# Attention block with latent keys: the column-tiled matmuls gathered into fewer runs, and the opening's splitting re-shared

## The edit

The slots at which a batch's key blocks are multiplied with the latents are gathered: groups 0, 2 and 3 have all four blocks at one slot (10, 35, 49), group 1 its first at 17 and the other three at 29; the ones of a group are made at the slot where the next group's blocks are multiplied, those of group 3 together with those of group 2. GpSimd's adds, VectorE's inversion and spreading, and most other slots move too. In the last batch GpSimd makes the adds of groups 0 and 1, VectorE those of groups 2 and 3. In the opening the folded query weights are made in two halves, without the tile `w_query`; in round -1 ScalarE copies the projections of the second batch out of PSUM and GpSimd makes their low parts from the copies; and TensorE makes matmuls there whose results nothing reads (`keep_awake`).

```diff
...
-WEIGH_AT = [[9, 9, 9, 13], [17, 21, 21, 21], [32, 34, 34, 34], [47, 50, 50, 50]]
-ONES_AT = [21, 34, 50, 50]
-LAST_WEIGH_AT = [[12, 17, 17, 17], [31, 31, 31, 31], [37, 37, 37, 37], [44, 49, 52, 65]]
-LAST_ONES_AT = [31, 40, 44, 46]
...
+WEIGH_AT = [[10, 10, 10, 10], [17, 29, 29, 29], [35, 35, 35, 35], [49, 49, 49, 49]]
+ONES_AT = [29, 35, 49, 49]
+LAST_WEIGH_AT = [[10, 13, 13, 14], [21, 21, 25, 31], [33, 40, 40, 40], [42, 51, 52, 52]]
+LAST_ONES_AT = [33, 40, 52, 54]
...
-READ_AT = [16, 30, 37, 50]
...
+READ_AT = [14, 29, 37, 52]
...
-INVERT_AT = 6
-SPREAD_AT = [8, 9, 14, 18]
...
+INVERT_AT = 5
+SPREAD_AT = [6, 7, 8, 10]
...
-SCALE_AT = [14, 15, 22, 22]
-ADD_AT = [[7, 9, 19], [27, 30, 30], [41, 41, 44], [45, 46, 48]]
...
+SCALE_AT = [14, 14, 16, 17]
+ADD_AT = [[25, 25, 25], [25, 28, 29], [30, 33, 34], [40, 51, 54]]
...
-LAST_ADD_AT = [[19, 19, 22], [24, 24, 24], [30, 30, 32], [32, 41, 41]]
-BUSY = [1, 6, 9, 1]
...
+LAST_ADD_AT = [[10, 22, 22], [22, 24, 25], [28, 29, 34], [40, 40, 42]]
+AWAKE = 8
+BUSY = [1, 6, 0, 1]
...
+POOL_GROUPS = 2
...
+def add_at(b, g, j):
+    return (LAST_ADD_AT if b == B - 1 else ADD_AT)[g][j - 1]
...
+        early = totals[0][:].rearrange("p e q -> p (e q)")
+        x_copy, keys_copy = early[:, 0:L], early[LD:2 * LD, L:2 * L]
...
+        product_banks = [(y_bank, den_bank), ring[0:2]]
...
+        def low_by_pool(t):
+            return t == -1
...
+                def take_low(n):
+                    pool.wait_ge(f_free, F_UNITS + n + 3)
+                    if n > 0:
+                        pool.wait_ge(low_made, n)
+                    if n == 0:
+                        pool.wait_ge(xh_made, 2)
+                        nc.gpsimd.tensor_tensor(x_low[:], x_copy, x_high[:].bitcast(F32), ALU.subtract).then_inc(low_made, 1)
+                    elif n == 1:
+                        pool.wait_ge(kh_made, 2)
+                        low = keys_staged[LD:2 * LD, :]
+                        nc.gpsimd.tensor_tensor(low, keys_copy, low.bitcast(F32), ALU.subtract).then_inc(low_made, 1)
+                    else:
+                        g = n - 2
+                        pool.wait_ge(qh_made, G + g + 1)
+                        nc.gpsimd.tensor_tensor(q_low[:, g // 2, :, g % 2, :], y_sb[:, g].rearrange("p (w q) -> p w q", q=HALF_TILE),
+                                                q_high[:, g // 2, :, g % 2, :].bitcast(F32), ALU.subtract).then_inc(low_made, 1)
...
-                            for turn, at in enumerate(ADD_AT[g]):
-                                if there and t + off < B - 1 and at == u - SCORES * off:
-                                    add_probs(off, g, turn + 1)
+                            for j in range(1, TT):
+                                if there and (t + off < B - 1 or g < POOL_GROUPS) and u - SCORES * off == add_at(t + off, g, j):
+                                    add_probs(off, g, j)
...
+                            nc.scalar.activation(x_copy, front_bank(t, n)[:], ACT.Copy).then_inc(f_free, 1)
...
+                            nc.scalar.activation(y_sb[:, g], front_bank(t, n)[:], ACT.Copy).then_inc(f_free, 1)
...
+            def transpose_weights(half):
                 pe.wait_ge(w_loaded, 2 * DMA)
-                for j in range(H // 2):
-                    nc.tensor.transpose(ring[j // 4][:, (j % 4) * P:(j % 4 + 1) * P], wq_in[:, j * P:(j + 1) * P], identity[:])
-                    last = nc.tensor.transpose(ring[2][:, j * LD:(j + 1) * LD], wk_in[:, j * P:(j + 1) * P], identity[0:LD, 0:LD])
+                q_bank, k_bank = (ring[0], ring[2]) if half == 0 else (ring[1], score0)
+                for n in range(HG):
...
-            def query_products():
-                pe.wait_ge(w_act, 1)
-                for j in range(H // 2):
+            def query_products(half):
+                pe.wait_ge(w_act, half + 1)
+                for n in range(HG):
                     for odd in range(2):
                         rows = slice(odd * HD, (odd + 1) * HD)
-                        last = nc.tensor.matmul(ring[odd][:, j * LD:(j + 1) * LD], wq_t[rows, j, :], wk_t[rows, j, :],
-                                                start=True, stop=True)
+                        last = nc.tensor.matmul(product_banks[half][odd][:, n * LD:(n + 1) * LD], wq_t[rows, half * HG + n, :],
+                                                wk_t[rows, half * HG + n, :], start=True, stop=True)
...
+                        pe.wait_ge(w_dve, 6 + (u - QUERY_UNIT) // 2)
...
+                def keep_awake(n):
+                    for _ in range(n):
+                        nc.tensor.matmul(score0[:, 0:P], identity[:], identity[:], start=True, stop=True)
...
+                                if t == -1:
+                                    keep_awake(1)
...
+                        if t == -1 and u == front_at[0]:
+                            pe.wait_ge(f_free, LATENT_UNIT)
+                            keep_awake(AWAKE)
...
-            def keep_queries():
-                dve.wait_ge(w_pe, 5)
+            def keep_queries(half):
+                dve.wait_ge(w_pe, 6 + half)
+                js = slice(half * HG, (half + 1) * HG)
+                of = [bank[:, 0:HG * LD].rearrange("p (j c) -> p j c", c=LD) for bank in product_banks[half]]
                 for odd in range(2):
-                    ins = nc.vector.tensor_scalar(w_query[:, :, odd, :],
-                                                  ring[odd][:, 0:H // 2 * LD].rearrange("p (j c) -> p j c", c=LD),
-                                                  HD ** -0.5, None, ALU.mult)
-                link(ins)
-                link(nc.vector.tensor_copy(query_high[:], w_query[:]))
-                nc.vector.tensor_tensor(query_low[:], w_query[:], query_high[:].bitcast(F32),
-                                        ALU.subtract).then_inc(w_dve, 1)
+                    last = nc.vector.tensor_scalar(query_high[:, js, odd, :], of[odd], HD ** -0.5, None, ALU.mult)
+                link(last)
+                for odd in range(2):
+                    last = nc.vector.scalar_tensor_tensor(query_low[:, js, odd, :], of[odd], HD ** -0.5,
+                                                          query_high[:, js, odd, :].bitcast(F32), ALU.mult, ALU.subtract)
+                last.then_inc(w_dve, 1)
...
-                        wait_batch(dve, den_done, t, off, G, max(g - 1, 0))
-                    else:
-                        wait_batch(dve, added, t, off, G * GROUP_ADDS, g * GROUP_ADDS + j - 1)
+                        wait_batch(dve, den_done, t, off, G, g - 1)
+                    wait_batch(dve, added, t, off, G * GROUP_ADDS, g * GROUP_ADDS + j - 1)
...
```

More of the change, by code:

```diff
@@ L144 @@
-READ_AT = [16, 30, 37, 50]
-SUM_AT = 4
-STATS_AT = 6
-LOW_AT = [14, 17, 21, 31, 34, 39]
+FRONT_ACT_AT = [2, 4, 13, 16, 18, 28, 32, 35, 38]
+NORM_AT = [9, 10, 10, 10]
+TAIL_ACT_AT = 41
+READ_AT = [14, 29, 37, 52]
+SUM_AT = 5
+STATS_AT = 5
+LOW_AT = [14, 17, 19, 28, 32, 36]
 TAIL_SUM_AT = 27
-TAIL_STATS_AT = 28
+TAIL_STATS_AT = 27
 OUT_AT = 43
-NEXT_STATS_AT = 21
-INVERT_AT = 6
-SPREAD_AT = [8, 9, 14, 18]
-SCALE_AT = [14, 15, 22, 22]
-ADD_AT = [[7, 9, 19], [27, 30, 30], [41, 41, 44], [45, 46, 48]]
@@ L179 @@
-BUSY = [1, 6, 9, 1]
+NEXT_STATS_AT = 17
+INVERT_AT = 5
+SPREAD_AT = [6, 7, 8, 10]
+SCALE_AT = [14, 14, 16, 17]
+ADD_AT = [[25, 25, 25], [25, 28, 29], [30, 33, 34], [40, 51, 54]]
+FIRST_RSTD_AT = 37
+RSTD_AT = 13
+TAIL_RSTD_AT = 33
+BIAS_AT = 3
+TAIL_BIAS_AT = 28
+OPENING_FRONT_AT = [0, 2, 6, 13, 18, 19, 27, 36, 41]
+OPENING_FRONT_ACT_AT = [0, 9, 22, 30, 32, 35, 37, 40, 41]
+OPENING_NORM_AT = [8, 12, 13, 14]
+OPENING_VALUES_AT = 3
+OPENING_KEEP_AT = 4
+OPENING_SUM_AT = 1
+OPENING_STATS_AT = 3
+OPENING_LOW_AT = [25, 26, 27, 30, 37, 38]
@@ L180 @@
+OPENING_NEXT_STATS_AT = 24
+OPENING_FIRST_RSTD_AT = 40
+OPENING_RSTD_AT = 7
+OPENING_BIAS_AT = 4
+LAST_ADD_AT = [[10, 22, 22], [22, 24, 25], [28, 29, 34], [40, 40, 42]]
+AWAKE = 8
+BUSY = [1, 6, 0, 1]
 WIDE_FROM = GROUP_SCORES
 GROUP_ADDS = TT - 1
+POOL_GROUPS = 2
 def max_at(b):
@@ L321, in macaron_block @@
         kh_made = sem("kh_made")
+        low_made = sem("low_made")
         x1_saved = [sem("x1_saved0"), sem("x1_saved1")]
@@ L600, in scale_y @@
                     nc.gpsimd.tensor_tensor(y_norm[:, g, :], y_sb[:, g, :], y_norm[:, g, :], ALU.mult).then_inc(y_normed, 1)
+                def take_low(n):
[14 more added lines that the diff above has]
+                                                q_high[:, g // 2, :, g % 2, :].bitcast(F32), ALU.subtract).then_inc(low_made, 1)
                 for u in range(SCORES):
+                    for n, at in enumerate(OPENING_LOW_AT):
+                        if low_by_pool(t) and u == at:
+                            take_low(n)
                     if is_first(t) and u == 0:
@@ L719, in front_copy @@
                         if is_first(t):
-                            mask_queries(0, EARLY_MASKS)
-                            keep_transposed()
```

(34 more changed lines are left out.)

74 lines of the change are left out of this document (32 added, 42 removed).

## What the kernel has to compute

```python
x = x + 0.5 * ffn(layernorm(x))
x = x + attn(layernorm(x))
x = x + 0.5 * ffn(layernorm(x))

# ffn: w quantised to int4 (scale = max|w| / 7), plus a low-rank part
y = x @ w_int4 + bias + (x @ a) @ b               # 128x128, rank 16
# attn: keys and values come from a latent of 32 numbers
q = einsum('bld,dhk->blhk', x, Wq)                # 16 heads of 64
latent = einsum('bld,dc->blc', x, Wkv_down)       # 32
k = einsum('blc,chk->blhk', latent, Wk_up)
v = einsum('blc,chk->blhk', latent, Wv_up)
p = softmax(where(causal, q @ k / 8, -big))
out = einsum('bqhd,hdo->bqo', p @ v, Wout)
```

## Where the time went without the edit

| | before |
|---|---|
| time, median of 3 (us) | 799.28 (798.09 to 802.14) |
| profiled execution (us) / its span | 799.71 / 797.5 |
| granted TensorE clock, mean | 0.988 |
| busy over the span: TensorE / VectorE / ScalarE / GpSimd (us) | 764.4 / 637.3 / 509.3 / 628.1 |
| busy from 240 to 360 us, the same engines (us of 120) | 119.79 / 102.94 / 81.07 / 106.04 |
| busy from 60 to 80 us (us of 20), clock 0.83 | 18.07 / 17.20 / 10.49 / 6.32 |
| GpSimd's add over 128x1536 (`add_probs`, j = 1) | x60, 3478 ns each |
| GpSimd's adds over 128x1024 and less | x120, 1835 ns each |
| GpSimd's scaling, 128x512 | x60, 1328 ns each |
| VectorE's low parts, 128x512 | x64, 684 ns each |
| TensorE's longest wait from 0 to 80 us behind `query_low` (its weight load) | 4.0 |

### One profiled run, no edit

How to read it: one execution, slowest core, us unless ns; L and a number is a source line. 1 busy time by engine, 2 the same in 40 slices (tenths; PEclk the granted TensorE clock), 3 DMA queues, 4 the chain that set the end, 5 groups by cost and what they waited for, 6 DMA issues and landing times.

```text
span 797.5 us, 20469 instructions
## 1 busy us (share of the span) xinstructions
PE 764.4 (96%) x7520; PEld 587.4 (74%) x7520; DVE 637.3 (80%) x1988; ACT 509.3 (64%) x993; POOL 628.1 (79%) x436
## 2 busy tenths in 40 slices
PE   5689999999999999999999999999999999999897
PEld 3556778778787777778787877878777877857576
DVE  3488878797878878897888879887888888876765
ACT  4365766667657666766757666776767666755660
POOL 4503879888998989888998989889898988878712
PEclk9988999999999999999999999999999999999999
DMA  4457272553627164453616264363626254360101
GB/s 115 95 124 174 53 158 72 120 128 81 162 49 161 46 147 101 107 143 81 154 41 157 65 140 108 89 160 74 148 50 154 72 125 112 81 141 2 29 2 41
DMA packets 81123, 80.97 MB, mean 102 GB/s; under 512 B 16048, under 2 KB 68544, under 8 KB 81024
## 3 DMA queue, kind: packets, MB, share of 16 engines
q1 hardware_dynamic: 80464, 78.47, 42.3%
q10 hardware_dynamic: 560, 1.20, 0.6%
HBM read 9.90 MB, written 8.39 MB: 23 GB/s over the span
## 4 chain that ended last, share of the span: by engine, by line
PE 85%; DVE 6%; SPq 2%; POOL 2%; ACT 2%; issue 2%; DMA 1%; ACTq 0%; DVEq 0%; POOLq 0%
PE bank L868 17%; PE bank L903 15%; PE bank L843 14%; PE bank L839 8%; PE bank L852 8%; PE bank L985 8%; PE bank L941 2%; PE bank L929 2%; SPq L398 2%; PE bank L943 2%; PE bank L942 2%; PE bank L932 2%; PE bank L1001 2%; DVE strip_max L1127 1%; PE bank L946 1%
## 5 line engine op out<-in xcount | busy, mean ns | idle before, releaser
L1127 DVE TENSOR_REDUCE strip_max<-bank 128x8 f32<-128x512 f32 (+1 forms) x384 | 254.2, 683 | 49.2 <-PE bank L903 48.5
L697 ACT ACTIVATE later_probs<-bank 128x512 f32<-128x512 f32 x384 | 216.3, 600 | 67.6 <-PE bank L843 41.9
L697 ACT ACTIVATE first_probs<-bank 128x384 f32<-128x384 f32 (+1 forms) x320 | 157.4, 512 | 139.7 <-PE bank L843 73.8
L593 POOL TENSOR_TENSOR totals<-totals,later_probs 128x1024 f32<-128x1024 f32 x120 | 220.2, 1835 | 11.5
L593 POOL TENSOR_TENSOR totals<-first_probs,later_probs 128x1536 f32<-128x1536 f32 x60 | 208.7, 3478 | 23.0 <-ACT later_probs L697 23.0
L903 PE MATMUL bank<-keys,q_stack 118*128 118x512 f32 (+7 forms) x1024 | 214.9, 304 | 3.0 <-DVE maxima L1127 1.2
L903 PEld LDWEIGHTS bank<-keys,q_stack 118*128 118x128 f32 x1024 | 177.7, 192 | 18.3 <-DVE strip_max L1127 3.7
L843 PE MATMUL bank<-q_stack,keys 119*128 119x384 f32 (+1 forms) x448 | 186.1, 424 | 2.8 <-ACT later_probs L697 1.7
L1127 DVE TENSOR_REDUCE maxima<-bank 128x1 f32<-128x512 f32 (+1 forms) x192 | 128.1, 681 | 3.9 <-PE bank L903 3.9
L843 PEld LDWEIGHTS bank<-q_stack,keys 119*128 119x128 f32 x448 | 83.6, 190 | 45.6 <-ACT first_probs L697 16.2
L839 PE MATMUL bank<-q_stack,keys 119*128 119x256 f32 x512 | 113.8, 304 | 0.9 <-DMA q_stack<-max_t 0.7
(11 more groups left out here) (144 smaller groups left out, 889.9 us busy)
## 6 DMA issues: line engine op xcount, KB each, us to landing
q_stack<-q_high SPq DMA_DIRECT2D x252, 128.0 KB, 2.4
q_stack<-q_low SPq DMA_DIRECT2D x128, 128.0 KB, 2.4
x_in<-in_L_attn_x_bld_dram SPq DMA_DIRECT2D x16, 256.0 KB, 3.5
out_dram<-x SPq DMA_DIRECT2D x16, 256.0 KB, 3.5
x_back<-out_dram SPq DMA_DIRECT2D x16, 256.0 KB, 3.1
out_dram<-x2b SPq DMA_DIRECT2D x16, 256.0 KB, 2.3
keys<-keys_staged SPq DMA_DIRECT2D x16, 192.0 KB, 2.9
keys<-keys_staged SPq DMA_DIRECT2D x32, 96.0 KB, 2.8
```

The lines of the kernel that those rows point to most:

```text
L593: nc.gpsimd.tensor_tensor(total, first_probs[g % 2][:, :, P:] if j == 1 else total, probs_of(g, j)[:], ALU.add).then_inc(added, 1)
L697: nc.scalar.activation(out, score_bank(t, u)[:, 0:heads * cols].rearrange("p (e q) -> p e q", e=heads), ACT.Exp).then_inc(exp_done, 1)
L1127: nc.vector.tensor_reduce(out, bank[:].rearrange("q (b k) -> q b k", k=strip), AX.X, ALU.max).then_inc(a_free, 1)
```

## Measured

New time over old: 0.9881, so faster.

| | before | after |
|---|---|---|
| time, median (us) | 799.3 (798.09 to 802.14, 4 runs) | 789.42 (788.73 to 793.21, 4 runs) |
| ratio, 95% interval | | 0.9881 (0.984 to 0.9922) |
| profiled execution's span (us) | 797.5 | 787.8 |
| granted TensorE clock, mean | 0.988 | 0.999 |
| most rounds of the steady stretch take (us) | 45.10 | 45.47 |

The kernel is 9.9 us faster. But the last row says that the steady rounds, where a gain of 12 us was forecast, became longer. The time has to be cut up before the gain can be placed. Two marks serve: the transpose of the maxima of the first half of batch 1 and that of batch 14, 13 rounds apart, both read from TensorE's timeline of one profiled execution of each kernel.

A forecast was written before the change was run, and what follows sets the result against it. The prediction took TensorE's own stream to set the time in the steady stretch, with VectorE nearer the limit in the opening. It summed 799.3 - 12 (steady) - 3.5 (opening) = 783.8, so 784 us, range 776 to 793.

The forecast's parts named there:

- three steps: Steady rounds: 11 to 13 us kept off; opening: 3 to 4 us off; last batch: 0.7 us more.
- Three visits fewer, 15 batches: Steady rounds: TensorE enters column-tiled work (latents, ones) at five slots a batch, not eight; 15 us off, 11 to 13 kept.
- The price: TensorE's stream: entering and leaving column-tiled work (latents and ones) once costs 0.33 to 0.35 us.
- The count: Steady rounds: TensorE enters column-tiled work at eight slots a batch before, five after; three fewer.
- The place: Steady rounds: TensorE, busy 119.79 of 120 us, sets the time; what counts is time taken from its own stream.
- longer visits starve VectorE and GpSimd: Steady rounds: their work for a batch stays as long, so only 11 to 13 of 15 us are kept.
- The opening gives 3 to 4 us.: Opening: six low parts leave VectorE (4 us), idle matmuls may hold the clock, halved query weights shorten one 4 us wait.
- the clock's: Opening: the idle matmuls may hold up TensorE's clock, 0.90 from 40 to 60 us; no size of its own.
- the 4 us counted: Opening: six low parts of about 0.68 us each leave VectorE, which is nearer the limit there.
- The last batch has two visits more, 0.7 us.: Last batch: TensorE enters column-tiled work two times more, costing 0.7 us.
- The way to the other side: Each batch: GpSimd's late adds delay ones and exponentials about 1.5 us, 22 in all; 806 us; slower by over 0.5%: 0.05.

## Review

### Why the prediction was right in its time and wrong in its steps

The forecast was 784 us, range 776 to 793; measured were 789.42 us. The time lies in the range and on the right side by luck: two of its three steps had the wrong sign, and their errors cancel in the main (the steady rounds +5.7 us where -12 was forecast, the opening -7.0 for -3.5, the closing -8.3 for +0.7, which the sum left out). (The marks are the transposes of the maxima of the first half of a batch: the opening ends at that of batch 1, the closing begins at that of batch 14, and 13 rounds lie between.) The main cause of the measured gain is what changed in the opening and in the last batch: -7.0 us and -8.3 us between the profiles of the two kernels, against +5.7 us in the steady rounds.

**"Three visits fewer, 15 batches: 15 us off the path, of which 11 to 13 stay." Wrong: the steady rounds got longer, 45.10 to 45.47 us.** With the steady slot lists of before put back into the changed kernel, the round fell to 45.12 us and the time to 786.03 us. By those profiles the new steady lists cost 5.2 us in the 13 rounds and 2.4 us ahead of them, and give 3.7 us back in the last rounds. The loss ahead is no scatter of the opening: from batch 0's mark to batch 1's it took 37.5 us in both profiles of the changed kernel with the steady lists of before, and 40.7 to 41.4 us in five with the new ones. Three things failed in the step.

- The price was right. One more lone visit in the kernel before lengthened its round by 0.34 us, where 0.33 to 0.35 had been read.
- The count was wrong. The price sits at the edges of a stretch of float32 matmuls, whichever they are, and not at the column tiling alone: in the starts of the timeline a score takes 0.08 us more behind an output projection (128x128, not tiled) too. In a round of before, three of the visits stood beside another float32 piece (two maxima transposes and an output projection) and shared its edges; after, one does. So the stretches of float32 in a round go from 16 to 15, not down by three, and their time, summed from start to next start and averaged over ten rounds, from 19.74 to 19.26 us: 0.5 us saved, not 1.0. (A stretch here is a row of float32 matmuls that nothing single-pass interrupts.) The page "TensorEngine Tiling (Array Packing)" of the Trainium skill says under "Key Properties" that a change of tiling mode drains TensorE. The visits' edges fit that, but the 0.08 us behind the untiled projection show that it is not the whole price here.
- The place was taken for indifferent. The rest of the round, the single-pass matmuls with their waits, went from 25.41 to 26.37 us, 0.96 us more for the same work (0.82 us where only rounds of the usual length are counted, the rest from a few longer ones). Of it, 0.34 us are the score behind group 3's run waiting for ScalarE; not all of the rest was traced to a wait. The forecast looked at TensorE's 119.79 busy us of 120 and took the stream as a sum. It is full, in part at least, because visits stand where another engine's round trip would show. Joined in the kernel before, where the round is 45.10 us, one visit fewer made it 45.37 us and four fewer 47.55 us, with waits at the emptied slots (0.19 us in the first; 0.62, 0.41 and 0.19 us in the second). Moving the changed kernel's last run from slot 49 to 50, with VectorE's inversion a slot later, gave a 2.24 us wait for VectorE's reductions and rounds of 48.3 to 50.0 us.

The forecast kept 2 to 4 us back for "longer visits starve VectorE and GpSimd". That was the right direction with the wrong mechanism: splitting the run left the wait for ScalarE behind it where it was, 0.35 us. That wait comes at scores that follow each other with nothing but a transpose between them; with the run moved to stand behind the transpose it was gone.

**"The opening gives 3 to 4 us." Right in kind, half in size: 7.0 us.** The 7.0 us hold 2.4 us of loss by the new steady lists, which work in it already; with the steady lists of before put back the opening mark came 9.4 us earlier than in the kernel before (87.5 us against 96.9). The term that was mis-sized is the clock's: it was only mentioned. Without the unread matmuls the clock from 40 to 60 us fell from 1.00 to 0.76, the opening mark came 4.2 us later and the time rose by 6.1 us. With the low parts back on VectorE the opening mark came 4.6 us later, close to the 4 us counted. Both sizes are uncertain by 2 to 3 us: in versions of the changed kernel with the same opening code the mark lay between 89.9 and 93.2 us. The two don't add up to 7.0 us: each holds with the other in place. In the kernel before the unread matmuls alone gave 2.5 us, but there the clock stayed at 0.91 from 20 to 60 us, and the profile has the shorter time in the closing and not in the opening. What halving the query weights gave was not run alone (TensorE's longest wait behind `query_low` went from 4.0 to 0.6 us), nor what the opening's own slot lists gave, nearly all of which changed; so how the opening's gain is shared out stays open in part.

**"The last batch has two visits more, 0.7 us." Wrong sign: the closing is 8.3 us shorter.** The forecast counted TensorE's visits only, where TensorE has room: from the mark of batch 14 to the end it was busy for 105.1 of 114.5 us. With the last batch's lists of before, all its adds on VectorE and nine unread matmuls ahead of the last second feed-forward put back, the closing took 111.1 us instead of 106.0, so 5.1 us come from those together, a part of them perhaps from the clock (0.79 instead of 1.00 from 751 to 759 us). With the steady lists of before it took 109.7 us, so some 3.7 us come from the changed steady lists working in the last rounds. The 8.3 us themselves are uncertain: the kernel before with unread matmuls in its opening, and the same closing code, closed in 111.6 us instead of 114.3.

**The way to the other side, GpSimd's adds coming late, 806 us:** it didn't come; in the stretch from 100 to 700 us TensorE waits for no add.

### What to carry to other kernels

An engine that is busy all the time in a pipeline tuned slot by slot isn't bound by the sum of its work: each piece may be covering another engine's latency, and to take it out or shift it by one slot can cost several times its price (a visit is worth 0.33 us a round; a run moved by one slot, with the inversion behind it, lost 3.4 us). Before counting a saving, look at what will stand between the dependent pieces at the place that is emptied. And cut a whole kernel's time into opening, steady rounds and closing before believing that a forecast came true: here the total was near the forecast, and the steady rounds had moved the other way. Such a stretch should be read from more than one profile: here the same opening code differed by more than 3 us, nearly the size of the effects that were looked for in it.

### What the runs showed of the hardware

- The 41 matmuls that nothing reads, put into a stretch where TensorE has gaps, shortened the changed kernel by 6.1 us (medians of 4 and of 10 runs): in the profiles the granted clock from 20 to 80 us was 1.00 with them and 0.76 to 0.88 without. They are no guarantee: in five other versions that keep them the clock was 0.91 from 20 to 40 us.
- Edges between float32 and single-pass matmuls cost about 0.1 us each: 0.33 us instead of 0.23 us ahead of the latents, 0.11 us behind them, and 0.11 to 0.14 us at the end of their own run.
- The opening's length varies where nothing in it was changed: the first maxima transpose of batch 0 came at 49.2, 49.8, 50.1, 51.6 and 52.2 us in the profiles of the changed kernel and of four versions of it with the same code up to there; batch 1's mark at 89.9, 90.6, 91.2, 93.0 and 93.2 us.
- The closing varies less in the changed kernel (106.0 to 106.1 us in five profiles with the same lists) than in the kernel before: 114.3 us, with the clock at 0.79 from 755 to 763 us, and 111.6 us in a version with the same closing and without such a fall.
